# The place of the filler products in the slots of two attention layers

## The edit

In each iteration the products of the `post` list come directly behind the next slot's scores. The run sums follow, and the last slot's contexts come at the end. Before, the contexts stood ahead of the run sums and the filler, except in the slots where they begin a group. The products, their data and the waits of each are the same, and so are the programs of all other engines.

```diff
             if i + 1 < plan.n:
                 self.pe_scores(pe, s, L, i + 1)
-            begins = i >= LAG and plan.slots[i - LAG][2] == 0
-            if not begins and i >= LAG:
-                self.pe_contexts(pe, s, L, i - LAG)
-            self.pe_run_sums(pe, s, L, i)
             for u in plan.post[i]:
                 self.pe_fill(pe, s, L, u)
-            if begins:
+            self.pe_run_sums(pe, s, L, i)
+            if i >= LAG:
                 self.pe_contexts(pe, s, L, i - LAG)
```

## The computation

```python
x = x + attn0(layernorm(x))      # causal, 16 heads of 64, low-rank q and kv (256)
x = x + experts(layernorm(x))    # 8 experts, softmax gate with a threshold
x = x + attn1(layernorm(x))      # full attention, 16 heads of 64, and x + out inside
x = x + group_attn(layernorm(x)) # 64 selected groups of 16 tokens

# both attentions, for each head:
scores = q @ k.T / 8             # 2048 x 2048 (layer 0: causal mask)
out = softmax(scores) @ v        # then the output projection
```

## Where the time went without the edit

| what | value |
|---|---|
| time, median of 3 runs | 3562.39 us (3560.6 to 3731.93) |
| the profiled execution: span of the slowest core | 3557.5 us (cores 3536.1 to 3557.5) |
| TensorE busy | 3205.7 us, 90% |
| VectorE busy | 2326.4 us, 65% |
| ScalarE busy | 1973.6 us, 55% |
| exps, L1238 | 1664 of 1072 ns; idle before them 261.2 us, 191.5 of it until scores (L760) came |
| row sums, L787 | 1408 of 357 ns; idle before them 72.0 us, 69.6 of it until VectorE's additions (L1516) |
| contexts, L809 | 3328 of 393 ns; idle before them 3.1 us |
| scores, L760 | 3328 of 379 ns; idle before them 51.0 us, 39.6 of it until exps (L1238) |
| filler, L669 | 5992 of 340 ns; idle before them 12.3 us |
| layer 0, 180 to 270 us | TensorE 81.70, ScalarE 78.71, VectorE 62.98 us busy of 90 |
| layer 1, 1260 to 1350 us | TensorE 87.18, ScalarE 86.09, VectorE 70.77 us busy of 90 |

### One profiled run, no edit

One profiled execution on the slowest core, in us unless ns is written; L12 is line 12 of the kernel. 1 busy time (PEld: TensorE's weight loads), 2 busy tenths in 40 slices (PEclk: granted clock), 3 DMA queues, 4 the chain that ended last, 5 costly groups with the idle time before them and its releaser, 6 DMA issues.

```text
span 3557.5 us, 58268 instructions; the slowest of 8 cores (3536.1 to 3557.5 us)
## 1 busy us (share of the span) xinstructions
PE 3205.7 (90%) x22692; PEld 1329.2 (37%) x22828; DVE 2326.4 (65%) x4108; ACT 1973.6 (55%) x2327; POOL 35.8 (1%) x71
## 2 busy tenths in 40 slices
PE   6998979999989899979669889799999898999896
PEld 3333344444443333323333334444444433333233
DVE  5776596544667777757557765964446676777575
ACT  3888661000259899972138886600003598999721
POOL 0000000000000000000000000000000000000000
PEclk9999989999999999999879999899999999999998
DMA  6010015310001110033450000153100011100333
GB/s 153 26 29 26 20 28 95 57 35 1 1 17 28 30 30 22 17 60 69 116 156 26 29 29 17 28 95 67 24 1 1 18 28 29 30 22 16 60 69 125
DMA packets 78472, 153.81 MB, mean 43 GB/s; under 512 B 45138, under 2 KB 45266, under 8 KB 73844
## 3 DMA queue, kind: packets, MB, share of 16 engines
q0 software_dynamic: 8880, 78.79, 12.5%
q1 hardware_dynamic: 69316, 71.28, 6.6%
HBM read 209.94 MB, written 17.30 MB: 64 GB/s over the span
## 4 chain that ended last, share of the span: by engine, by line
PE 63%; DVE 14%; DMA 11%; ACT 6%; issue 4%; SPq 1%; DVEq 0%; ACTq 0%
PE ps L941 22%; PE ps L669 11%; PE ps L809 9%; PE ps L760 9%; ACT pool L1238 4%; DMA pool<-row_sums 4%; DMA z<-pool 3%; PE ps L787 3%; DVE pool L1516 2%; DMA row_sums<-z 2%; DMA xres<-x 2%; PE ps L1031 2%; PE ps L667 2%; SPq L171 1%; PE ps L658 1%
## 5 line engine op out<-in xcount | busy, mean ns | idle before, releaser
L1238 ACT ACTIVATE pool<-ps,negc 128x1024 bf16<-128x1024 f32 (+3 forms) x1664 | 1672.5, 1072 | 261.2 <-PE ps L760 191.5
L941 PE MATMUL ps<-pool 128*128 128x512 bf16 x3994 | 901.7, 382 | 17.9 <-DVE xres L1691 11.7
L669 PE MATMUL ps<-pool 128*64 128x512 bf16 (+1 forms) x5992 | 753.7, 340 | 12.3 <-DVE pool L1451 6.8
L1516 DVE TENSOR_TENSOR pool<-pool 128x1024 bf16<-128x1024 bf16 x960 | 653.7, 684 | 52.2 <-ACT pool L1238 21.3
L760 PE MATMUL ps<-pool 64*128 64x512 bf16 (+3 forms) x3328 | 635.7, 379 | 51.0 <-ACT pool L1238 39.6
L809 PE MATMUL ps<-pool 128*64 128x512 bf16 (+3 forms) x3328 | 659.9, 393 | 3.1 <-DVE pool L1524 2.6
L1691 DVE SCALAR_TENSOR_TENSOR xres<-ps,w,xres 128x512 f32<-128x512 f32 x512 | 378.8, 750 | 386.6 <-PE ps L941 386.4
L941 PEld LDWEIGHTS ps<-pool 128*128 128x128 bf16 x4096 | 397.0, 98 | 503.3 <-issue 27.3
L669 PEld LDWEIGHTS ps<-pool 128*64 128x64 bf16 x5992 | 331.4, 110 | 197.6 <-issue 28.5
L1175 ACT ACTIVATE lnv<-mv,cst 128x2 f32<-128x2 f32 x48 | 14.4, 300 | 694.8 <-DVE mv L1381 694.8
L760 PEld LDWEIGHTS ps<-pool 64*128 64x128 bf16 x3328 | 159.9, 93 | 616.9 <-ACT pool L1238 330.1
(11 more groups left out here) (186 smaller groups left out, 2065.3 us busy)
## 6 DMA issues: line engine op xcount, KB each, us to landing
pool<-row_sums SPq DMA_DIRECT2D x256, 128.0 KB, 2.9
pool<-w_exp POOLq DMA_DIRECT2D x16, 2048.0 KB, 16.1
xres<-x SPq DMA_DIRECT2D x16, 1024.0 KB, 11.9
out<-xres SPq DMA_DIRECT2D x16, 1024.0 KB, 7.7
pool<-w_l1qk POOLq DMA_DIRECT2D x16, 512.0 KB, 5.5
pool<-w_l0o POOLq DMA_DIRECT2D x2, 2048.0 KB, 14.9
z<-pool SPq DMA_DIRECT2D x256, 2.0 KB, 1.8
pool<-w_l1v POOLq DMA_DIRECT2D x8, 512.0 KB, 6.9
```

Source lines behind the costliest of these rows:

```text
L669: ins = pe.go(pe.e.matmul(out[64 * h:64 * h + 64], lhsT[:, 64 * h:64 * h + 64], rhs, start=start, stop=stop, tile_position=(0, 64 * h)))
L941: ins = pe.go(pe.e.matmul(self.bank(b), self.pl(P1 + c * 2048 + t * 128, 128), self.pl(self.EXPERT_AT[ex] + c * 1024 + nh * 512, 512), sta ...
L1238: ac.go(ac.e.activation(at[:, :, c0:512], src, AF.Exp, bias=self.negc[:, hp % 2:hp % 2 + 1], scale=1.0)).then_inc(self.t_ex[L].sem)
L1516: dv.go(dv.e.tensor_tensor(acc, first, tile, ALU.add)).then_inc(self.t_ad[L].sem)
```

## On the chip

Change in run time: +1.3%.

The changed kernel took 3628.14 us, median of 5 runs (3594.85 to 3790.07), against 3562.39 us. The ratio to before is 1.0132, 95% interval [1.0094, 1.0171]: slower by a little over 1%. So 3595 to 3598 us is the time to explain, 34 to 37 us over the 3560.78 us that is the median of before counted the same way. The profiled execution has a span of 3593.3 us against 3557.5 us.

The account below looks back on a forecast made before the run. TensorE and ScalarE's exps, almost in balance near nine tenths of their slices, were taken to pace the slots. 3562 - 10 + 19 = 3571 us, less absorption by ScalarE, gave 3568 us, range 3545 to 3590.

Parts of the forecast that it names:

- Order alone costs nothing: Attention slots: same products, scores-filler-contexts takes 1.31 us and scores-contexts-filler 1.30 us, so reordering by itself adds no time.
- The gain at the run sums, 10 us: TensorE's run sums wait 69.6 us for VectorE's additions; filler ahead saves 0.3 to 0.5 us in 42 waits, counted -10 us.
- The loss at the ends, 19 us: Last contexts follow filler, delaying VectorE's sum-bank copies: 64 layer 0 ends at 0.2 us, 64 layer 1 at about 0.1 us.
- The absorption by ScalarE: Attention stages: balance of TensorE with ScalarE's exps absorbs part of the net loss, taking 3571 us to 3568 us.
- The other side, 3523 us: Run-sum waits are one link of a late-additions loop; filler breaks it, 40 us go, ends cost nothing; no separate chance given.

## Looking back

### Why the prediction was wrong

The forecast was 3568 us, within 3545 to 3590 us: 10 us won at the run sums, 19 us lost at the group ends. The three runs that count took 3594.85, 3598.0 and 3628.14 us, with a ratio of 1.0132 [1.0094, 1.0171] to before.

**The main cause.** The contexts that end a group stand behind the filler, so VectorE, which works through a fixed order, waits longer for them (181.3 us ahead of that copy, 114.9 us before). What stands behind the copy in VectorE's program comes later with it. With the group-ending products alone (the last contexts and, in layer 1, the last run sums) put back behind the scores, the filler still first elsewhere, the kernel took 3556.07 us, 0.9981 [0.9963, 0.9998] of the time before. The late ends thus cost about 40 us in the changed kernel: the 34 to 37 us that it was over before, and the 5 to 7 us that the kernel with early ends was under it. Counted by the two ratios, with the 3628.14 us in, it is 1.5%, 54 us.

**The step that failed** is the size of the loss at the ends, in layer 1 above all. I put it at 0.1 us for each of 64 ends, 6 us in all. From the first to the last scores of an attention stage, as the mean of eight cores, layer 1 took 29 us more over both sequences. The same measure gives 10 us in layer 0, against 13 us forecast. The gain of 10 us at the run sums, which should have paid for half of the loss, failed too: it did not come.

**Order alone costs nothing: held.** I had read from four slots of layer 1 that scores, filler, contexts take as long as scores, contexts, filler, 1.31 and 1.30 us. The kernel with the new order in all slots but the ends was not slower than before.

**The gain at the run sums, 10 us: not there in this kernel.** I took it that the filler ahead of the run sums gives VectorE time, and that part of the 69.6 us of waits would go. The sum was loose: 42 waits of 0.3 to 0.5 us are 13 to 21 us and not 10 to 18, and the two long waits are 15.0 and 11.0 us, not 15.0 us each. In the changed kernel the waits are 70.6 us. With only the run sums moved behind the filler, they fell by 19.5 us of idle time, and the idle time before the filler rose by 21.3 us; the time was 1.0008 [0.9996, 1.0021] of before. The filler can't always go either: some of its products wait for a bank that the same VectorE has to empty (13.2 us of the 37.8 us of idle time before the filler stand at one such eviction). A gain of 1 - 0.9981, 7 us, with an interval of 1 to 13 us, appears only where the ends stay early.

**The loss at the ends, 19 us: the right mechanism, mis-sized in this kernel.** I reckoned one copy, late by one slot's filler, at 0.1 to 0.2 us for each of 128 ends. In the order of before, with only the last contexts late, that sum is met: 1.0054 [1.0038, 1.0070], 19 us. In part that was luck, as by stage it is 10 us in layer 0 and 11 us in layer 1, not 13 and 6. With the run sums alone behind the filler the time was that of before, and with the contexts behind it in every slot but the run sums ahead of it one run took 3586.64 us, 24 to 29 us over before. Only with both late were 34 to 37 us lost, and two things that I left out belong to it. First, the second copy, that of the row sums, starts a trip through DMA, and in layer 1 it needs the last run sums. VectorE waits for the broadcast row sums at a fixed place in its program, 134.5 us over the program instead of 104.9 us. It was 98.8 us with only the last contexts late, 91.2 us with all contexts late and 108.0 us with only the run sums late, so it grew by 30 us only where both were late. With that place 3 slots later in layer 1 and TensorE's order left as changed, the kernel took 3560.59 us, 1.0000 [0.9987, 1.0013] of before; since that wait fell to 52.5 us, this also took away waits that the kernel before had. Second, an earlier filler releases a weight load earlier. On the slowest core the write of the row sums' reciprocals was issued 0.28 us behind a load of 512 KB and landed after 6.5 us; with the load held back it landed after 1.4 us, and the kernel's lowest runs were 3585.91 and 3590.21 us instead of 3594.85 and 3598.0 us. That is 8 to 9 us for both sequences, with too few runs for an interval. The remaining 12 us or so (40 - 19 - 9) were not taken apart, and the parts need not add up, since they act on the same waits.

**The absorption by ScalarE: not seen.** I took 3 us off since ScalarE and TensorE are in balance. ScalarE's idle time before the exps rose instead, with what it waited for scores going from 191.5 to 226.0 us, 34.5 us, about the whole loss. My reading, which no run tests, is that of two engines that take turns and are both near nine tenths busy neither has a reserve for the other's stall.

**The other side, 3523 us,** rested on late additions that feed themselves in a loop, which the filler would break. No run was near it. The lowest of any kernel here is 3548.31 us, with the early ends; the idle time moved from the run sums to the filler.

### What to carry to other kernels

Filler should go ahead of a product only if nobody waits for that product; the last product of an accumulation has a reader, and whatever order serves the other slots, that one goes first (0.9981 of the time before with it first, 1.0132 with it last). When a wait is to be filled with other work, look at what the other work waits for: if it needs the same engine, the wait only changes its name in the table, and the sum over all lines is what counts. And follow a late copy to the end of its chain, through its DMA, to the place where an in-order engine waits for the data: moving that wait by three slots was worth as much here as the whole order on TensorE (3560.59 us against 3562.39 us with the old order). Whether the same move would help the old order was not tried.

### What the runs showed of the hardware

A small write can wait for a large load of another queue. On the slowest core of the changed kernel a write of 4 KB, issued 0.28 us behind a load of 512 KB, took 6.5 us to land and the load 6.6 us; without the load beside it the write took 1.4 us. Over the eight cores and both sequences there are sixteen such writes, 0.28 to 0.29 us behind their load, and the next step went 5.6 to 6.7 us after each; the median over all 128 such writes of the slowest core is 1.53 us to the next step. The order alone doesn't decide: 48 other writes were issued 0.01 to 0.12 us behind such a load, and their next step went after 1.5 to 1.8 us. And issued 0.18 us ahead of the load, in the kernel before, it was still 4.16 us on the slowest core and 1.53 to 3.8 us on the others. What decides was not taken apart.

The Trainium skill, "DMA: Bandwidth & Descriptors", section "Queues, rings and completion order", says that the increment of the semaphore is a strongly ordered write that lands only after every earlier write of that DMA engine, across its queues. The landing of the write 0.2 us behind that of the load is in line with it, but no run here tests it, since the write's own packets were late: all 144 moved between 1230.9 and 1234.2 us, among those of the load, where in the kernel before 135 of the 144 had moved by 1217.0 us, 1.1 us after the issue.

A stall of TensorE can cost more than itself. Behind the one of 3.27 us the granted clock was 0.52 over the next 6 us (products of 0.61 us instead of 0.39 us a pair); the stall of 1.15 us at the same place before left it at 1.00. Of the sixteen stalls of 2.1 to 3.4 us at that place in the changed kernel each was followed by 0.50 to 0.66 over 5 us. The length of the stall alone doesn't decide: on one core of the kernel with the later scaling a stall of 1.68 us was followed by 0.66 and one of 2.12 us by 1.00.
